# Layer 1's norm takes centred rows that TensorE sums in PSUM, and x is added to beside it

## The diff under test

The rows that the norm needs are summed in PSUM by TensorE: the identity times the old centred rows `hx` opens each half, and the gate's result times a centring matrix (`middle`, the identity less 1/64 in each 64 x 64 block) is summed onto it. A second pair of products turns the plain result for the sum with `x`, which moves beside the norm on VectorE: its first half ahead of the sums of squares, its second behind them. Sums of rows and centring on VectorE go. ScalarE squares straight from PSUM, and scaling reads PSUM too. The second half of the weights' product goes behind the gate's products on TensorE, and its copy behind the root on ScalarE. The two wide products and three small ones at the head of layer 1 go. GpSimd builds `middle` ahead of layer 0's loop. The order of the tiles in `twin` changes, and `xt` is put back into order as it is copied.

```diff
+    centred, raw = ([bank[:, c][:, 0:2 * P] for c in halves] for bank in (ps_b, ps_d))
+    rows_before = hx[:].rearrange("p (q k) f -> p k q f", q=2)
...
             .then_inc(S["spread"], 1)
+        nc.gpsimd.memset(middle[:], 0.0).then_inc(S["middle"], 1)
+        pool.wait_ge(S["middle"], 1)
+        for rows in rows_of:
+            nc.gpsimd.memset(middle[rows, rows], -1.0 / F).then_inc(S["middle"], 1)
+        pool.wait_ge(S["middle"], 3)
+        nc.gpsimd.tensor_tensor(middle[:], middle[:], ident[:], ALU.add).then_inc(S["middle"], 1)
...
                       start=False, stop=True).then_inc(S["diff"], 1)
-        weights.square(pe, ps_c[:, halves[1]], other_t, range(HEADS // 2, HEADS))
+        for part in range(2):
+            nc.tensor.matmul(centred[part], ident[:], rows_before[:, 2 * part:2 * part + 2], start=True, stop=False)
+        after("middle", 4)
...
             after("res", part + 1)
-            for k in (2 * part, 2 * part + 1):
-                last = nc.tensor.transpose(ps_b[:, part * HALF + (k % 2) * P:part * HALF + (k % 2 + 1) * P],
-                                           res[:, k * P:(k + 1) * P], ident[:])
+            tiles = [res[:, k * P:(k + 1) * P] for k in (2 * part, 2 * part + 1)]
+            for k, tile in enumerate(tiles):
+                last = nc.tensor.matmul(centred[part][:, k * P:(k + 1) * P], tile, middle[:], start=False,
+                                        stop=(k == 1))
+            last.then_inc(S["centred"], 1)
+            for k, tile in enumerate(tiles):
+                last = nc.tensor.transpose(raw[part][:, k * P:(k + 1) * P], tile, ident[:])
             last.then_inc(S["res_t"], 1)
-        keep_busy(ps_d[:, 0:P], 5)
+        weights.square(pe, ps_c[:, halves[1]], other_t, range(HEADS // 2, HEADS))
+        keep_busy(ps_c[:, 0:P], 6)
...
             tt(res[:, c], res[:, c], base[:, c], ALU.add).then_inc(S["res"], 1)
-        for part in range(2):
-            after("res_t", part + 1)
-            tiles = x[:].rearrange("p (q k) f -> p k q f", q=2)[:, 2 * part:2 * part + 2]
-            tt(tiles, tiles, ps_b[:, part * HALF:part * HALF + 2 * P].rearrange("p (k q f) -> p k q f", k=2, f=F),
-               ALU.add).then_inc(S["added"], 1)
...
             fn(mix[:, c], ps_a[:, p * HALF:p * HALF + 2 * P], ACT.Tanh, scale=0.5).then_inc(S["wt"], 1)
-        weights.copy_squared(act, ps_c[:, halves[1]])
...
     last_act = sb("last_act", [P, NT, F])
-    norm = LayerNorm(nc, ctx, "layer1", cat[0][:].rearrange("p (k f) -> p k f", f=F), eps)
+    centred, raw, ps_g = carried
+    norm = RowNorm(nc, ctx, "layer1", cat[0], eps, centred, done["centred"])
     twin = sb("twin", [P, NT, 2, F])
-    hx_rows = [twin[:, m, 0, :] for m in range(NT)]
+    hx_rows = [twin[:, SLOT[m], 0, :] for m in range(NT)]
...
     folded, out_sum = sem("folded"), sem("out_sum")
-    mask_made, ones_set = sem("mask_made"), sem("ones_set")
+    mask_made, ones_set, added = sem("mask_made"), sem("ones_set"), sem("added")
+    ps_rows = [at.ps_score[0][:, c] for c in halves]
+    columns = lambda part: xt[:].rearrange("p (q s k n) -> p s q k n", q=2, s=2, k=2)[:, part]
...
 
-            pe.wait_ge(weights.g_ready, 1)
-            for q in range(2):
-                nc.tensor.matmul(banks[q], ident[:], ww[:, 0:4, :].rearrange("p h d -> p (h d)"), start=True, stop=True)
...
 
-            pe.wait_ge(norm.squared, 2)
-            keep_busy(3)
-            pe.wait_ge(norm.rooted, len(norm.parts) if norm.first else 1)
+            pe.wait_ge(norm.rooted, 1)
             keep_busy(2)
-            for q in range(2):
-                pe.wait_ge(norm.normed, q + 1)
-                for m in range(TPH * q, TPH * (q + 1)):
-                    last = nc.tensor.transpose(at.ps_score[0][:, m * P:(m + 1) * P],
-                                               twin[:, m].rearrange("p c f -> p (c f)"), ident[:])
+            for part in range(2):
+                pe.wait_ge(norm.normed, part + 1)
+                for n in range(TPH):
+                    last = nc.tensor.transpose(ps_rows[part][:, n * P:(n + 1) * P],
+                                               twin[:, TPH * part + n].rearrange("p c f -> p (c f)"), ident[:])
...
             keep_busy(3)
+            pe.wait_ge(weights.g_ready, 1)
+            pe.wait_ge(added, 2)
...
             first_vector(dve)
-            dve.wait_ge(done["added"], 2)
-            norm.on_vector(dve, x, hx, twin)
+            rows = x[:].rearrange("p (q k) f -> p k q f", q=2)
+
+            def add_rows(part):
+                dve.wait_ge(done["res_t"], part + 1)
+                tiles = rows[:, 2 * part:2 * part + 2]
+                nc.vector.tensor_tensor(tiles, tiles, raw[part].rearrange("p (k q f) -> p k q f", k=2, f=F), ALU.add)\
+                    .then_inc(added, 1)
+
+            add_rows(0)
+            for part in range(2):
+                norm.vary(dve, part)
+            add_rows(1)
+            norm.scale(dve, twin)
...
             dve.wait_ge(xt_turned, 2)
-            nc.vector.tensor_copy(xt[:, halves[1]], at.ps_score[0][:, halves[1]]).then_inc(xt_ready, 1)
+            nc.vector.tensor_copy(columns(1), ps_rows[1].rearrange("p (k q n) -> p q k n", k=2, q=2)).then_inc(xt_ready, 1)
...
             copy = lambda out, src: nc.scalar.activation(out, src, ACT.Copy)
-            norm.on_scalar(act, hx)
+            norm.on_scalar(act)
+            weights.copy_squared(act, ps_g)
...
             act.wait_ge(xt_turned, 1)
-            copy(xt[:, halves[0]], at.ps_score[0][:, halves[0]]).then_inc(xt_ready, 1)
+            copy(columns(0), ps_rows[0].rearrange("p (k q n) -> p q k n", k=2, q=2)).then_inc(xt_ready, 1)
...
             first_gpsimd(pool)
-            pool.wait_ge(done["added"], 2)
+            pool.wait_ge(added, 2)
...
             layer3.sync(sp, out)
+
+
+class RowNorm:
+
+
+    def __init__(self, nc, ctx, name, squares, eps, rows, centred):
+        self.nc, self.squares, self.eps, self.centred = nc, squares, eps, centred
+        self.rows = rows
+        sb = lambda n: ctx.enter_context(nc.sbuf_tensor(f"{name}_ln_{n}", [P, NT], F32))
+        self.var, self.root, self.rstd = (sb(n) for n in ("var", "root", "rstd"))
+        sem = lambda n: nc.alloc_semaphore(f"{name}_ln_{n}")
+        self.squared, self.varied, self.rooted, self.inverted, self.normed = (
+            sem(n) for n in ("squared", "varied", "rooted", "inverted", "normed"))
+        self.four = [slice(TPH * part, TPH * (part + 1)) for part in range(2)]
+
+    def on_scalar(self, act):
+        for part, rows in enumerate(self.rows):
+            act.wait_ge(self.centred, part + 1)
+            self.nc.scalar.activation(self.squares[:, part * 2 * P:(part + 1) * 2 * P], rows, ACT.Square,
+                                      scale=F ** -0.5).then_inc(self.squared, 1)
+        act.wait_ge(self.varied, 2)
+        self.nc.scalar.activation(self.root[:], self.var[:], ACT.Sqrt, bias=self.eps[:, 0:1]).then_inc(self.rooted, 1)
+
+    def vary(self, dve, part):
+        dve.wait_ge(self.squared, part + 1)
+        self.nc.vector.tensor_reduce(self.var[:, self.four[part]],
+                                     self.squares[:, part * 2 * P:(part + 1) * 2 * P].rearrange("p (t f) -> p t f", f=F),
+                                     AX.X, ALU.add).then_inc(self.varied, 1)
+
+    def scale(self, dve, doubled):
+        vector = self.nc.vector
+        dve.wait_ge(self.rooted, 1)
+        vector.reciprocal(self.rstd[:], self.root[:]).then_inc(self.inverted, 1)
+        dve.wait_ge(self.inverted, 1)
+        for part, rows in enumerate(self.rows):
+            factor = self.rstd[:, self.four[part]].unsqueeze(2).broadcast_to([P, TPH, F])
+            for c in range(2):
+                last = vector.scalar_tensor_tensor(out=doubled[:, self.four[part], c, :],
+                                                   in0=rows.rearrange("p (t f) -> p t f", f=F), scalar=0.0,
+                                                   in1=factor, op0=ALU.max, op1=ALU.mult)
+            last.then_inc(self.normed, 1)
```

More of the change, by code:

```diff
@@ L52, in layer0 @@
     av_rep, av_neg = sb("av_rep", [P, P]), sb("av_neg", [P, P])
+    middle = sb("middle", [P, P])
     ones, sel = sb("ones", [P, P]), sb("sel", [P, PAIRS, 2, F], F32R)
@@ L92, in layer0 @@
              "b_in zc_done r_done ex_done t_done c_in u_done folded "
-             "si si_out g d sg sg_out diff wt base dw res res_t added")
+             "si si_out g d sg sg_out diff wt base dw res res_t middle centred")
     S = {n: nc.alloc_semaphore(f"l0_{n}") for n in names.split()}
@@ L627, in layer0 @@
                           "he_ex ut_out lce ind_out si_out").split(), 1)
-    left.update(dict.fromkeys("selectors xt v sg diff res_t ll beta blo split clo hlin g dw res added hh lean tanh_b bhi "
+    left.update(dict.fromkeys("selectors xt v sg diff res_t ll beta blo split clo hlin g dw hh lean tanh_b bhi "
                               "chi sg_out wt".split(), 2))
```

(10 more changed lines are left out.)

## The computation

```python
def _layernorm(x, axis=-1, eps=1e-05):
    m = jnp.mean(x, axis=axis, keepdims=True)
    v = jnp.var(x, axis=axis, keepdims=True)
    return (x - m) / jnp.sqrt(v + eps)

# x: (8, 1024, 64), adj: (1024, 1024)
h = jnp.maximum(_layernorm(x, axis=-1), 0.0)
x = x + _L0_gnn_ref(h, ...)      # ends in: out = einsum('bnk,bnkf->bnf', coefs2, pair), a gate between two results
h = jnp.maximum(_layernorm(x, axis=-1), 0.0)
x = x + _L1_gnn_ref(h, adj, ...) # per head: h @ W, s = h h^T * graph, softmax, product with h; 8 heads, then one more
h = jnp.maximum(_layernorm(x, axis=-1), 0.0)
x = x + _L2_gnn_ref(h, adj, ...)
h = jnp.maximum(_layernorm(x, axis=-1), 0.0)
x = x + _L3_gnn_ref(h, adj, ...)
return x
```

## Baseline

| | before |
|---|---|
| time, median of 3 runs | 410.95 us (410.93 to 412.33) |
| profiled execution: its own time, its span | 410.97 us, 409.2 us |
| busy share PE, DVE, ACT, POOL | 93%, 76%, 74%, 40% |
| mean granted TensorE clock, slowest core | 0.985 |
| chain that ended last, by engine | PE 55%, DVE 19%, ACT 12%, issue 8%, POOL 5% |

### Its profile

One profiled execution on the slowest core, in us unless ns is written; L12 is line 12 of the kernel. 1 busy time (PEld: TensorE's weight loads), 2 busy tenths in 40 slices (PEclk: granted clock), 3 DMA queues, 4 the chain that ended last, 5 costly groups with the idle time before them and its releaser, 6 DMA issues.

```text
span 409.2 us, 8006 instructions; the slowest of 8 cores (407.1 to 409.2 us)
## 1 busy us (share of the span) xinstructions
PE 378.8 (93%) x3144; PEld 199.0 (49%) x3144; DVE 312.0 (76%) x572; ACT 303.9 (74%) x477; POOL 163.1 (40%) x140
## 2 busy tenths in 40 slices
PE   8877999999999889999999999999999899888884
PEld 7653333333446344544454444445443356756753
DVE  4699999999868896877778777878723957785883
ACT  5799799998836686777768677777744947976982
POOL 3205799999930654444334344444400001000003
PEclk9978999999999999999999999999999999999999
DMA  5790000000000000000000000000000000000001
GB/s 132 229 198 17 0 2 0 1 2 0 1 2 0 2 0 2 2 2 2 0 2 2 2 2 0 2 2 2 0 2 0 2 2 0 2 2 2 0 4 26
DMA packets 9493, 6.61 MB, mean 16 GB/s; under 512 B 7280, under 2 KB 8432, under 8 KB 9456
## 3 DMA queue, kind: packets, MB, share of 16 engines
q1 hardware_dynamic: 9456, 6.10, 6.2%
HBM read 5.84 MB, written 0.26 MB: 15 GB/s over the span
## 4 chain that ended last, share of the span: by engine, by line
PE 55%; DVE 19%; ACT 12%; issue 8%; POOL 5%; DVEq 0%; ACTq 0%; POOLq 0%
PE bank L720 12%; PE bank L882 11%; PE bank L693 8%; DVE l_prob L665 5%; POOL l_r L160 5%; DVE l_zc L371 4%; PE bank L732 4%; ACT l_prob L1766 3%; ACT l_ex L536 2%; PE bank L912 2%; PE bank L1586 2%; DVE l_pt L712 2%; ACT l_prob L1760 2%; PE l_ps_d L202 2%; PE l_ps_c L185 1%
## 5 line engine op out<-in xcount | busy, mean ns | idle before, releaser
L683 POOL TENSOR_SCALAR l_prob<-l_prob,l_rowinv 128x1024 f32<-128x1024 f32 x64 | 71.7, 1121 | 89.9 <-DVE l_rowinv L679 88.1
L672 ACT ACTIVATE l_prob<-l_prob,l_negmax 128x1024 f32<-128x1024 f32 x72 | 82.5, 1148 | 32.2 <-DVE l_negmax L665 32.1
L665 DVE CUSTOM_DVE_ANT_0 l_prob<-bank,mask 128x1024 f32<-128x1024 f32 x72 | 87.5, 1217 | 13.2 <-PE bank L882 12.0
L160 POOL TENSOR_TENSOR l_r<-l_r,l_ex 128x1024 f32<-128x1024 f32 x32 | 75.7, 2388 | 23.1 <-ACT l_ex L536 22.9
L693 PEld LDWEIGHTS bank<-ident,l_prob 64*128 64x128 f32 x1152 | 44.5, 138 | 53.1 <-issue 35.1
L712 DVE COPY l_pt<-bank 128x512 f32<-128x512 f32 x72 | 49.4, 687 | 26.0 <-PE bank L693 26.0
L882 PE MATMUL bank<-y,xt 64*128 64x512 f32 x256 | 63.3, 606 | 1.0 <-DVE l_negmax L665 0.6
L705 ACT ACTIVATE l_pt<-bank 128x512 f32<-128x512 f32 x72 | 42.5, 591 | 18.0 <-PE bank L693 17.2
L693 PE MATMUL bank<-ident,l_prob 64*128 64x64 f32 x1152 | 49.8, 225 | 3.9 <-DVE l_pt L712 3.5
L720 PE MATMUL bank<-l_pt,twin 128*64 128x512 f32 x224 | 52.6, 600 | 0.0
L530 ACT ACTIVATE l_r<-l_zc,l_nagg 128x1024 f32<-128x1024 f32 x32 | 36.7, 1147 | 7.0 <-DVE l_zc L371 6.8
(11 more groups left out here) (297 smaller groups left out, 554.3 us busy)
## 6 DMA issues: line engine op xcount, KB each, us to landing
pairs<-in_adj_dram SPq DMA_DIRECT2D x4, 1024.0 KB, 11.6
l_ww<-in_L_gnn_Wh_dram SPq DMA_DIRECT2D x2, 256.0 KB, 16.0
x<-in_x_dram SPq DMA_DIRECT2D x1, 256.0 KB, 3.1
l_r<-in_L_gnn_H_dram SPq DMA_DIRECT2D x1, 256.0 KB, 3.4
l_wo<-in_L_gnn_W_out_dram SPq DMA_DIRECT2D x1, 256.0 KB, 15.0
out_dram<-x SPq DMA_DIRECT2D x1, 192.0 KB, 2.4
l_w_in<-in_L_gnn_W_dram SPq DMA_DIRECT2D x2, 32.0 KB, 2.6
l_fcw<-in_L_gnn_fcW_dram SPq DMA_DIRECT2D x2, 32.0 KB, 7.9
```

Source lines behind the costliest of these rows:

```text
L160: nc.gpsimd.tensor_tensor(r[s % 4][:], r[s % 4][:], ex[s % 2][:], ALU.add).then_inc(S["t_done"], 1)
L665: self.nc.vector.tensor_tensor_reduce(out=self.prob[i % 4][:], in0=score, in1=mask, scale=-1.0, scalar=3.0e38, op0=ALU.add, op1=ALU.min, a ...
L672: self.nc.scalar.activation(self.prob[i % 4][:], self.prob[i % 4][:], ACT.Exp, bias=self.negmax[:, c], scale=-1.0, accum_out=self.rowsum[: ...
L683: self.nc.gpsimd.tensor_scalar(self.prob[i % 4][:], self.prob[i % 4][:], self.rowinv[:, i % 4:i % 4 + 1], 1.0, ALU.mult, ALU.mult).then_in ...
```

## Measured

About level: a run takes 0.29% less time than it did.

| | before | after |
|---|---|---|
| time, median of 22 runs each | 410.98 us | 410.02 us |
| ratio of the times, 95% interval | 1 | 0.9971 (0.9962 to 0.9980) |
| profiled execution: its own time, its span | 410.97 us, 409.2 us | 410.02 us, 408.3 us |
| span of the fastest and the slowest core | 407.1 and 409.2 us | 405.5 and 408.3 us |
| mean granted TensorE clock, slowest core | 0.985 | 0.982 |

The ratio makes the kernel 1.19 us faster (410.98 x 0.0029), with 0.82 to 1.56 us inside the interval. Disturbed executions are left out of the ratio.

The account below looks back on a forecast made before the run. The prediction took one serial chain, from gate result to first projection, to bound all engines. Scaling at 126.46 instead of 128.22 saves 1.76, passed whole: 410.95 - 1.76 is 409.2 us, range 408.4 to 410.4.

Parts of the forecast that it names:

- The serial chain bounds all engines here: From gate result to layer 1's first projection, one serial chain bounds all engines; shortening it shortens the kernel one for one.
- ScalarE's table load sets the squares a little later than TensorE: Before layer 1's scaling: centred rows at about 124.80, table load and dummy until about 124.60, second square ending by 125.40.
- The additions to x cost nothing beside the norm: At layer 1's norm, VectorE adds the first half to x while it would wait, the second during the root.
- So the saving passes whole: Behind scaling, VectorE's xt copy ends at about 129.33 instead of 131.09, still last, so all 1.76 us reach the end.
- the lost fillers cost nothing: On TensorE, the filler products removed by the change cost nothing in themselves; no size was given.
- ScalarE's later copy of `xt` is hidden: Behind the root, squared-weights copy (about 0.6) and table load (1.48) put ScalarE's xt copy at about 128.3; VectorE's ends last.
- The clock falls at the start of layer 1: Without wide fillers, clock at 1.2 GHz for some five microseconds, about 413 us; chance of over 0.5% slower 0.05.

## Looking back

### Why the prediction came true in direction and missed in size

The forecast was 1.76 us less, 409.2 us, with a range of 408.4 to 410.4. Measured were 410.02 us and, by the ratio of the times, 1.19 us less. The time lies inside the range, but no term of the sum stood for what was lost on the way; that the range had room for it is luck.

**Main cause.** The kernel became 1.19 us faster because layer 1's scaling, the first write of the normalized rows, starts 1.67 us sooner behind VectorE's last wide product in layer 0 (10.57 us, 12.24 before, on every core within 0.02). The addition to x, the row sums and the centring no longer stand in series on VectorE between the gate's result and the squares; one pair of TensorE products does. These lines of the kernel before, from its slowest core's timeline, show the three of them behind the transposes, and the wait of TensorE for the scaled rows:

```profile
124.36 0.44 PE L354 MATMUL l_ps_b<-ident,l_r 128*128 128x128 f32 x2 [0.36 <-DVE l_r L504]
...
124.84 0.42 DVE L508 TENSOR_TENSOR x<-x,l_ps_b 128x256 f32<-128x256 f32 x1 [0.20 <-PE l_ps_b L354]
...
125.29 0.74 DVE L1316 TENSOR_REDUCE layer_ln_total<-x 128x4 f32<-128x256 f32 x2
...
125.95 0.75 DVE L1319 SCALAR_TENSOR_TENSOR hx<-layer_ln_total,x 128x256 f32<-128x256 f32 x2
...
129.03 1.33 PE L969 MATMUL bank<-ident,twin 128*128 128x128 f32 x8 [0.28 <-DVE twin L1336]
```

This needs both halves of the change. With the weights' product and its copy moved but the centring left on VectorE, the stretch stayed at 12.23 us and the time at a ratio of 1.0008 (0.9996 to 1.0020). With the centring on TensorE and that product and copy left in front, the stretch was 11.53 us and the ratio 0.9986 (0.9974 to 0.9997). That the wide fillers (products whose result nobody reads) at the head of layer 1 went was not tested by itself; before the change TensorE stood idle 0.28 us for the scaled rows behind them, so there they held nothing up.

**The serial chain bounds all engines here:** right. Taking 1.67 us out of it moved everything behind it, and 1.10 us of it reached the end in the profiles; only the 0.15 us told below were TensorE's own.

**ScalarE's table load sets the squares a little later than TensorE:** wrong in order, by little. Load and dummy ended at 124.65 as forecast (124.60), but the last centred rows came at 124.43 + 0.68 = 125.11, not 124.80, so TensorE set the second square. The mis-sized term is the pair of centring products, taken to cost what two transposes cost, 0.44 us; it took 0.68, with four records where the transposes have two, and started 0.07 us later than they had (124.36). From the end of the second square (125.52) to scaling (126.58) it was 1.06 us, as forecast. Scaling came 1.67 us sooner, not 1.76. On that load, the Trainium skill (ScalarE: Activation LUTs, What ACT_TABLE_LOAD costs) states about 1283 ns, and the trace agrees with 1.28 us in both kernels.

**The additions to x cost nothing beside the norm:** right. The second ended at 125.90 + 0.41 = 126.31, and the root, for which VectorE had to wait, at 126.32.

**"So the saving passes whole":** this is the step that failed. About 0.5 us of 1.67 was lost on the way, in three places.

- 0.15 us: fillers. The prediction said that the lost fillers cost nothing, and never asked about the moved ones. Eight products nobody reads (six, then two) stood in TensorE's queue and ran until 128.00, while the first scaled rows were there about 127.35 (scaling's start at 126.58, and 0.77 for half of its writes as in the kernel before). With two instead of six, scaling to `xt` took 2.17 us, not 2.33.
- 0.31 us: VectorE's instruction supply, 255 us later in layer 3. One copy waited 1.19 us instead of 0.83, with its input there 0.48 us ahead, at the same copy on all cores; a transfer of 8 KB of instructions began just behind. Four tiny writes more on VectorE, 572 instructions as before the change and not 568, took the gap away (17.22 us from first to last exponential, 17.53 with the change alone) and the transfer back to a place between two layers. So the gap goes with the length of the stream and not with the work at this copy; that the wait itself is for instructions is inferred. The Trainium skill (Runtime: NRT & Kernel Launch, Instruction fetch mechanics) says that crossing a block of instructions is mostly hidden; here the transfer between the layers cost nothing (31.86 us from layer 2's first exponential to layer 3's with it, 31.87 without), and the one in layer 3 came with 0.31 us.
- 0.06 us between the copies of `xt` and `y` (the first projection's result), in every kernel with the new norm. TensorE starts the projection 0.14 us behind the copy instead of 0.04, and waits for two semaphores more there. The wait for the weights' copy is not enough to cause it: with the product and copy moved in the kernel before, TensorE has that wait at the same place, and the stretch is 1.98 us as before. The rest was not tested, and the cause stays open.

With the first two out together, the stretches sum to 1.6 us less than before, and the ratio was 0.9953 (0.9932 to 0.9974).

**ScalarE's later copy of `xt` is hidden:** right. ScalarE was free for it at 128.31 (forecast 128.3); it started at 128.48 and ended at 129.08, VectorE's ended at 129.60.

**The clock falls at the start of layer 1** (the way to a slower kernel, about 413 us): it did not in the changed kernel; the granted clock was 1.00 there on all eight cores. It did on one core of the kernel before with the product and copy moved and nothing in their place. That core's span was 409.6 us, 2.4 us more than that of another core that had come to layer 0's last wide product at the same time (407.2), and not some four.

### What to carry to other kernels

A product on TensorE can take sums and centring off a serial chain between engines, but the engine that comes next must be free by then: the chain alone gave 0.71 us, the move of the table load alone 0, both 1.67. Fillers ahead of a real product are sized by when its input arrives; once the chain is shortened they must be shortened too. When a gain thins out far behind the change, compare stretches between the same instructions core by core: around this change they repeat within 0.03 us, and over 216 us within 0.1, where the time of the whole kernel varies by 1 us.

### What the runs showed of the hardware

- VectorE can stand about 0.35 us longer at a place set by the length of its instruction stream and not by its work there: four instructions fewer brought such a gap onto the chain 255 us later (a wait of 1.19 us against 0.83), and four tiny writes took it off again.
- A plain product of 128 x 128 float32 costs TensorE more than a transpose of the same size: 0.68 us for a pair, against 0.44 in the kernel before; in a row 0.26 against 0.13 (six fillers in 1.56 us, eight transposes in 1.04).
- With the weights' product moved behind the gate and nothing in its place, TensorE stood idle 0.89 us there. On seven cores nothing followed; on one the clock fell right behind it. Its windows (length, busy times, then granted clock, DMA share, GB/s):

```profile
121.00:124.00 3.00, 2.00 (x10) 1.77 (x11) 2.45 (x8) 1.67 (x3) 0.35 (x2) 0.72 0.00 0
124.00:127.00 3.00, 3.00 (x7) 1.64 (x7) 2.45 (x9) 1.76 (x5) 0.06 (x1) 0.50 0.00 0
```

At 0.50 (1.2 GHz) the wide fillers took 3.73 us instead of 1.94 and held up the transposes: scaling to `xt` took 4.22 us on this core and 2.18 on the others, and it became the slowest.
